# Fifteen of 32 score-row spreads by DMA and ScalarE in place of TensorE products

### Which function is being tuned?

```python
def layer0(x, adj, W_l, W_r, a):          # per head: additive scores, masked softmax
    Wh_l = leaky_relu((x @ W_l).reshape(B, H, N, d), 0.2)
    Wh_r = leaky_relu((x @ W_r).reshape(B, H, N, d), 0.2)
    e = Wh_l @ a + swapaxes(Wh_r @ a, 2, 3)
    att = softmax(where(adj > 0, e, NEG), axis=-1)
    return elu((att @ Wh_r).reshape(B, N, H * d))

def layer1(x, adj, W, a1, a2):
    h = einsum('bnf,hfo->bhno', x, W)
    s1, s2 = einsum('bhno,ho->bhn', h, a1), einsum('bhno,ho->bhn', h, a2)
    e = leaky_relu(s1[..., :, None] + s2[..., None, :], 0.2)
    att = softmax(where(adj > 0, e, NEG), axis=-1)
    h_prime = einsum('bhnm,bhmo->bhno', att, h)
    return transpose(h_prime, (0, 2, 1, 3)).reshape(B, N, H * d)

x = layernorm(x + layer0(x, adj, ...))    # x: 16 x 1024 x 512 float32, H = 8, d = 64
x = layernorm(x + layer1(x, adj, ...))    # adj: 16 x 1024 x 1024 int32
```

### What does the change do?

The even units, and unit 1, are spread as before. For the 15 odd units from 3 on, VectorE first copies the full rows of scores (8 heads by 512) from PSUM to SBUF beside its subtraction in `rows1_low`, a DMA saves them to memory (`save_rows`), a DMA per unit brings one row to all 128 partitions of one of two buffers (`load_row`), and ScalarE copies that buffer into the bank of PSUM where the product would have put it (`copy_row`). The buffers lie over the weights of the second layer, which are free once its projections are done; `kept` lies over buffers that are free at the time. The lists of all engines are changed to place the new pieces, and a few neighbours change places; the last two stores change theirs. The core of the diff, without the lists and the semaphores' declarations:

```diff
-        "store1": tiles,
+        "store1": tiles[:-2] + [(1, 7), (1, 6)],
...
-        "spread": units,
+        "spread": units[0:2] + units[2::2],
+        "copy_row": units[3::2],
+        "load_row": units[3::2],
+        "save_rows": [(b, half) for b in range(B) for half in range(2)],
...
+            row_buf = [shared.enter_context(nc.sbuf_tensor(f"row_buf{i}", [P, NH], F32)) for i in range(2)]
...
+        with ExitStack() as shared:
+            kept1 = shared.enter_context(nc.sbuf_tensor("kept1", [P, N], F32))
...
+        kept = [ev[EV - 1][:, :, :, :].rearrange("p i a c -> p (i a c)"), kept1[:, :]]
...
+            def save_rows(b, half):
+                sp.wait_ge(rows_kept, 2 * b + half + 1)
+                sp.dma_start(rows_d[b, :, half * NH:(half + 1) * NH], kept[b][0:H, half * NH:(half + 1) * NH]).then_inc(rows_saved[half], 16)
+
+            def load_row(b, n):
+                h, half, _ = unit(b, n)
+                k = (b * U + n) // 2 - 1
+                if k == 0:
+                    sp.wait_ge(projected, 2 * B * T)
+                sp.wait_ge(rows_saved[half], 16 * (b + 1))
+                if k - 1 > 0:
+                    sp.wait_ge(row_copied, k - 1)
+                sp.dma_start(row_buf[k % 2][:, :], rows_d[b, h:h + 1, half * NH:(half + 1) * NH].broadcast_to([P, NH])
+                             ).then_inc(row_loaded[k % 2], 16)
...
                     act.wait_ge(neg_a2_ready, b + 1)
+                    if m == 2:
+                        for saved in rows_saved:
+                            act.wait_ge(saved, 16)
...
+            def copy_row(b, n):
+                m = b * U + n
+                k = m // 2 - 1
+                act.wait_ge(row_loaded[k % 2], 16 * (k // 2 + 1))
+                act.wait_ge(gate_ready, m - 1)
+                act.activation(ps_b[1], row_buf[k % 2][:, :], ACT.Copy).then_inc(row_copied, 1)
...
             def rows1_low(b, half):
                 m = 2 * b + half
                 dve.wait_ge(s_rows_hi_ready, m + 1)
+                if half == 0:
+                    if b == 0:
+                        dve.wait_ge(aggregated, 2 * B * T)
+                        dve.wait_ge(narrow_ready, T)
+                        dve.wait_ge(elu_ready, B * T)
+                    else:
+                        dve.wait_ge(projected, 2 * B * T)
+                dve.tensor_scalar(kept[b][0:H, half * NH:(half + 1) * NH], ps_rows[b][0:H, :], 1.0, None, ALU.mult).then_inc(rows_kept, 1)
                 low = slice(32, 32 + H)
                 dve.tensor_tensor(s_rows[b][low, half, :], ps_rows[b][low, :],
                                   s_rows[b][low, half, :].bitcast(F32), ALU.subtract).then_inc(s_rows_ready, 1)
...
-                    dve.wait_ge(spread, m + 1)
+                    dve.wait_ge(*((row_copied, m // 2) if m % 2 and m > 1 else (spread, m + 1 if m < 2 else m // 2 + 2)))
```

In the lists, each `copy_row` stands between evictions of ScalarE. The list of the issuing engine, from the first new piece on:

```diff
-        "... load_x1*8 load_residual*4 store1*2 load_residual*2 "
-        "store1*2 load_residual*2 store1*12 "),
+        "... load_x1*8 save_rows load_residual*2 save_rows "
+        "load_residual*2 load_row*6 save_rows load_row*2 save_rows load_row*2 store1*2 load_residual*2 load_row store1*2 "
+        "load_residual*2 load_row store1 load_row store1 load_row store1 load_row store1*9 "),
```

More of the change, by code:

```diff
@@ L87 @@
         "load_w0 load_xt*2 load_w0*3 load_xt*4 load_w1 load_xt*10 load_rows*4 store_x1*4 load_rows*4 store_x1*4 "
-        "load_rows*4 load_x1*8 store_x1*4 load_rows*4 store_x1*4 load_x1*8 load_residual*4 store1*2 load_residual*2 "
-        "store1*2 load_residual*2 store1*12 "),
[3 rows of a table added]
 }
@@ L166, in streams, with program @@
         "spread_top1": batches,
-        "spread": units,
+        "spread": units[0:2] + units[2::2],
+        "copy_row": units[3::2],
+        "load_row": units[3::2],
+        "save_rows": [(b, half) for b in range(B) for half in range(2)],
         "sums1": [(b, (n, i)) for b, n in units for i in range(TH)],
     }
-def program(nc, xT, x, adjT, W_r, a, W, a1, a2, out, x1_d):
+def program(nc, xT, x, adjT, W_r, a, W, a1, a2, out, x1_d, rows_d):
     B, N, D = x.shape
@@ L377, in program @@
         spread = sem("spread")
+        rows_kept = sem("rows_kept")
+        rows_saved = [sem(f"rows_saved{half}") for half in range(2)]
+        row_loaded = [sem(f"row_loaded{i}") for i in range(2)]
+        row_copied = sem("row_copied")
         gate_ready = sem("gate_ready")
@@ L519, in norm1 @@
                              ).then_inc(stored[slot(b, t)], 16)
-            run("sync", {"load_w0": load_w0, "load_xt": load_xt, "load_w1": load_w1, "load_rows": load_rows,
+            def save_rows(b, half):
[11 more added lines that the diff above has]
+                             ).then_inc(row_loaded[k % 2], 16)
+            run("sync", {"save_rows": save_rows, "load_row": load_row,
+                 "load_w0": load_w0, "load_xt": load_xt, "load_w1": load_w1, "load_rows": load_rows,
                  "store_x1": store_x1, "load_x1": load_x1, "load_residual": load_residual, "store1": norm1})
@@ L524, in _ @@
                 sp.wait_ge(x1_stored[i], 16 * len(range(i, B * T, ROWS)))
-            for s in range(T + TH):
+            for half in range(2):
+                sp.wait_ge(rows_saved[half], 16 * B)
+            for s in [*range(TH, T + TH), 0, 1, slot(B - 1, T - 1), slot(B - 1, T - 2)]:
                 sp.wait_ge(stored[s], 16 * sum(slot(b, t) == s for b in range(B) for t in range(T)))
@@ L862, in divide1 @@
                 ins.then_inc(y_ready, 1)
-            run("scalar", {"load_adj": load_adj, "load_w0": load_w0, "split_x": split_x, "leaky": leaky, "split_w1": split_w1, "pick": pick_heads,
+            run("scalar", {"copy_row": copy_row, "load_adj": load_adj, "load_w0": load_w0, "split_x": split_x, "leaky": leaky, "split_w1": split_w1, "pick": pick_heads,
                  "turn_w1": turn_w1, "low_w1": low_w1, "spread_top0": weigh_start,
@@ L1346 @@
     x1_d = nc.dram_tensor("x1_scratch", (n, nodes, D), F32, kind="Internal").ap()
-    program(nc, *ins, out, x1_d)
+    rows_d = nc.dram_tensor("rows_scratch", (n, 8, nodes), F32, kind="Internal").ap()
+    program(nc, *ins, out, x1_d, rows_d)
     res = run_bass_kernel_spmd(nc, maps, core_ids=list(range(CORES)))
```

### What did one profiled run look like?

One profiled execution on the slowest core, in us unless ns is written; L12 is line 12 of the kernel. 1 busy time (PEld: TensorE's weight loads), 2 busy tenths in 40 slices (PEclk: granted clock), 3 DMA queues, 4 the chain that ended last, 5 costly groups with the idle time before them and its releaser, 6 DMA issues.

```text
span 388.1 us, 7919 instructions; the slowest of 8 cores (384.7 to 388.1 us)
## 1 busy us (share of the span) xinstructions
PE 372.3 (96%) x2827; PEld 358.8 (92%) x2827; DVE 305.5 (79%) x580; ACT 261.4 (67%) x737; POOL 264.1 (68%) x270
## 2 busy tenths in 40 slices
PE   7999999999999999999999999999999999999980
PEld 5787889999999998999999999999999999999980
DVE  2467779888868662337799899999999999998983
ACT  4455254065472754665667789789998888978994
POOL 2423378486826265543349899998998999988772
PEclk9989999999999989999999999999999999999995
DMA  8967947603368616312000000000000420000005
GB/s 205 222 186 202 260 125 217 206 11 110 108 190 252 208 57 174 101 54 56 0 3 2 3 0 3 0 2 3 1 2 29 135 57 27 30 29 27 3 29 189
DMA packets 19899, 34.11 MB, mean 88 GB/s; under 512 B 6034, under 2 KB 6034, under 8 KB 19860
## 3 DMA queue, kind: packets, MB, share of 16 engines
q1 hardware_dynamic: 17556, 25.21, 22.3%
q10 hardware_dynamic: 2304, 8.39, 7.9%
HBM read 25.20 MB, written 8.39 MB: 87 GB/s over the span
## 4 chain that ended last, share of the span: by engine, by line
PE 85%; DVE 9%; DMA 2%; issue 1%; POOL 1%; ACT 1%; SPq 0%; POOLq 0%; DVEq 0%; ACTq 0%
PE ps_four L1312 13%; PE ps_pair L1288 13%; PE ps_y L1312 13%; PE ps_y L1215 11%; DVE gate L1039 6%; PE ps_pair L1215 5%; PE ps_four L1163 4%; PE ps_four L1165 3%; PE ps_four L1164 3%; PE ps_y L1247 2%; PE ps_y L1246 2%; PE ps_y L1245 2%; PE ps_y L1239 2%; PE ps_y L1241 2%; PE ps_y L1240 2%; PE ps_four L1271 2%
## 5 line engine op out<-in xcount | busy, mean ns | idle before, releaser
L1039 DVE SCALAR_TENSOR_TENSOR gate<-ps_four,fac,at 128x512 fp32r<-128x512 f32 x256 | 171.9, 740 | 8.7 <-PE ps_y L1312 7.9
L1288 PE MATMUL ps_pair<-xs,at 128*128 128x260 f32 x512 | 72.4, 283 | 0.0
L1312 PE MATMUL ps_four<-xs,gate 128*128 128x260 f32 x512 | 68.4, 283 | 0.3 <-DVE gate L1039 0.3
L1312 PE MATMUL ps_y<-xs,gate 128*128 128x260 f32 x496 | 67.3, 282 | 0.0
L1288 PEld LDWEIGHTS ps_pair<-xs,at 128*128 128x128 f32 x512 | 66.8, 188 | 0.4
L1312 PEld LDWEIGHTS ps_four<-xs,gate 128*128 128x128 f32 x512 | 64.4, 188 | 0.7 <-DVE gate L1039 0.5
L1312 PEld LDWEIGHTS ps_y<-xs,gate 128*128 128x128 f32 x496 | 63.7, 188 | 0.5
L824 ACT ACTIVATE ax<-ps_pair,fac 128x130 f32<-128x130 f32 x128 | 40.5, 375 | 15.8 <-PE ps_pair L1288 15.7
L625 POOL TENSOR_TENSOR xs<-xw,xs 128x1040 fp32r<-128x1040 f32 x16 | 35.9, 2246 | 19.4 <-ACT xs L809 19.4
L642 POOL TENSOR_TENSOR ev<-ev,ax 128x520 f32<-128x520 f32 (+1 forms) x32 | 37.9, 1185 | 7.2 <-ACT ax L824 3.0
L639 POOL TENSOR_TENSOR ev<-ev 128x520 f32<-128x520 f32 (+1 forms) x32 | 34.9, 1091 | 2.6 <-ACT ev L845 2.6
(11 more groups left out here) (168 smaller groups left out, 834.5 us busy)
## 6 DMA issues: line engine op xcount, KB each, us to landing
hh<-adjT ACTq DMA_DIRECT2D x16, 512.0 KB, 4.6
x_res<-x_scratch SPq DMA_DIRECT2D x24, 256.0 KB, 4.1
hh<-xT SPq DMA_DIRECT2D x16, 256.0 KB, 4.5
x_res<-x SPq DMA_DIRECT2D x16, 256.0 KB, 5.4
x_scratch<-x_res SPq DMA_DIRECT2D x16, 256.0 KB, 2.2
out<-x_res SPq DMA_DIRECT2D x16, 256.0 KB, 2.1
x_res<-W_r SPq DMA_DIRECT2D x4, 256.0 KB, 6.6
x_res<-W SPq DMA_DIRECT2D x4, 256.0 KB, 5.8
```

The lines of the kernel that those rows point to most:

```text
L1039: ins = dve.scalar_tensor_tensor(out=gate[m % 2][:, u, :], in0=ps_b[m % 2], scalar=fac[b][:, 0, u, h:h + 1], in1=at32[:, u, half * NH:(hal ...
L1288: mm = pe.matmul(ps_ax[:, 0:4 * C], at32[:, u, c * P:(c + 1) * P], xs[:, s:s + 2, u, 2:4, :].rearrange("p s a c -> p s (a c)"), start=(u = ...
L1312: mm = pe.matmul(gated_sum(M)[:, 0:4 * C], gate[m % 2][:, u, i * P:(i + 1) * P], xs[:, (b * H + h) % Q, u, :, :].rearrange("p a c -> p (a ...
```

### How long did it take before?

| | before |
|---|---|
| measured, median of 3 | 389.49 us (388.7 to 390.28) |
| the profiled execution: its own time | 389.79 us |
| its span in the profile, slowest core | 388.1 us |
| TensorE busy | 372.3 us (96%) |
| VectorE busy | 305.5 us (79%) |
| ScalarE busy | 261.4 us (67%) |
| GpSimd busy | 264.1 us (68%) |

### What was predicted before the run?

TensorE was taken to bound the second layer for most of its time, VectorE's gates from about 275 to 306 us. Products -2.8, VectorE's copies +1.0 and ScalarE's +0.3 made -1.5 us: 388.0 us, range 385.4 to 391.0.

### Faster or slower?

Change in run time: +0.42%.

The changed kernel takes 391.02 us (median of 21 runs, 389.09 to 392.71) where the kernel before takes 388.94 us in the same comparison: a ratio of 1.0042, 95% interval 1.0029 to 1.0055. It is slower by about 1.6 to 2.1 us. A second comparison in another session gave 390.17 us against 387.60 us, ratio 1.0055 (1.0027 to 1.0082). Medians here are of all executions of a kernel, the ratios leave out the few (up to 422 us) in which the cores of one or both dies showed a lower granted clock.

What follows compares the result with a forecast made beforehand.

Steps and rivals of the forecast that it cites:

- What a spread takes on TensorE, 0.23 us: A spread is one 512-column product; its successor starts 0.23 us behind it, so 15 removed give at most 3.5 us.
- Of 3.5 us, 2.8 us come back, as TensorE bounds the layer outside 275 to 306 us: In the second layer about 12 of 15 removed spreads count, 2.8 us; from 275 to 306 us VectorE's gates set the chain.
- ScalarE's copies cost 0.3 us: 15 copies of 128x512 on ScalarE, 8.7 us in all; one or two from 270 to 290 us delay evictions, 0.3 us.
- VectorE's four copies of score rows cost 1.0 us: Four copies, 0.68 us each; the second batch's two fall in or near VectorE's stretch: up to 1.4 us, 1.0 counted.
- The loads have an idle stretch to themselves, so cost nothing: The DMA that brings a row has an almost idle stretch to itself; the sum has no term for it.
- The strongest way to the slower side: Copies in ScalarE's fixed queue hold evictions; a third to a half on the path, 391.5 us; over 0.5% slower: 0.19.

### Why was the prediction wrong?

The prediction was 388.0 us, 1.5 us faster; measured was 391.02 us against 388.94. Main cause: the 15 copies of 128x512 that ScalarE got stand in its fixed list ahead of evictions that TensorE waits for. Added alone to the kernel before, with every product left in place, they made it 0.38% slower (391.85 against 389.96 us) and the stretch from the first to the last product with gates 2.1 us longer, 194.6 us for 192.6 on the mean of the cores. The whole change made that stretch 194.5 us in one profile and 195.5 us in another. And what the copies cost was not paid for: the 15 removed products gave back only 0.8 us of their 3.2 us.

- **What a spread takes on TensorE, 0.23 us.** Right. With the 15 products done twice the stretch grew by 3.75 us, 0.25 us for each.
- **Of 3.5 us, 2.8 us come back, as TensorE bounds the layer outside 275 to 306 us.** This step failed. With the products removed and nothing in their place the stretch became 191.8 us, 0.8 us shorter, and the whole ratio was 0.9969. TensorE did set the pace, but others were right behind it: in the stretch TensorE's products shrank by 3.2 us and its waits grew by 2.2 us. The traces name VectorE's gates and ScalarE's evictions for a good half of that growth; what the many delays under 0.1 us wait for stays open. Whether another order of the engines' fixed lists would give back more was not run. I had read a TensorE busy all the time, and a chain of waits through it, as room on the other engines. They say which engine is last, not by how much: VectorE was busy 19.5 of 20 us and ScalarE 19.97 of 20 us from 270 to 290 us.
- **ScalarE's copies cost 0.3 us.** This step failed too, by about as much. The duration was right (0.58 us forecast, 0.61 us measured, 0.52 us of the queue each), the price was not: 1.7 to 2.7 us in the stretch, by three pairs of kernels that differ in the copies (from 192.8 to 194.5 us in the changed kernel, from 191.8 to 194.5 us in it without loads and VectorE's copies, from 192.6 to 194.6 us on the kernel before), and 0.3 to 0.6% of the time. It was counted only where ScalarE was full over 20 us. But the products without gates have a single bank: when they wait, their next group starts 0.14 us after the eviction ends, so that a copy ahead of an eviction can hold TensorE up where ScalarE is not full too. In the changed kernel TensorE waited 0.61 us behind one copy, and 0.44 us and 0.26 us in stretches where ScalarE was busy 18.3 and 16.6 of 20 us.
- **VectorE's four copies of score rows cost 1.0 us.** Not a fixed sum. They take 0.65 to 0.68 us each, as forecast. With them and all loads left out of the changed kernel the stretch stayed at 194.5 us; with ScalarE's copies gone as well, leaving them out made it 1.0 us shorter, 191.8 us for 192.8. What part of that is theirs and what the loads' was not separated.
- **The loads have an idle stretch to themselves, so cost nothing.** Nearly right for the mean beside ScalarE's copies, not without these and not for the slowest core. Leaving the loads and VectorE's copies out gave a ratio of 1.0031 where the change has 1.0042 and, in a second session, 1.0055; in the kernels without ScalarE's copies it was 0.9969 in place of 1.001. In the second session the slowest core lost 0.7 us more than the mean of the cores; one core stood 3.9 us for its residual, whose reload waits for the landing of a store. That the row loads lengthen that landing was not isolated.
- **What was left out of the sum.** The end of the program behind the gated products is 1.0 us shorter, 10.9 us for 11.9. The lists place the last norms and the last two stores otherwise: in the six profiles with the changed end it is 10.8 to 11.5 us on the mean of the cores, in the three with the end of before 11.7 to 12.0 us. No run changed the end alone. The stretch and the end together are 0.9 us longer than before in the first profile of the changed kernel and 1.8 us in the second, on the mean of the cores.

The strongest way to the slower side named this mechanism, copies holding up the evictions behind them, and put 391.5 us on it. That the number is so near is partly luck. It let a third to a half of 8.7 us (2.9 to 4.4 us) stand against 3.5 us from the products; measured were 1.7 to 2.7 us against 0.8 us. And no copy had idle time of ScalarE in front of it, so none waited for gates or for its row.

Two pages bear on this. The Trainium skill says in Perfetto Trace Analysis, Identifying the Most-Contended Engine, that the busy share of matmuls is not a good measure of TensorE's distance from its limit, and to use, with the arithmetic done, the busy share of the weight loads. Before the change both were full, 187.7 us and 186.3 us of the 188 us from 182 to 370 us, and neither told what a removed product gives back, 0.8 us of 3.2 us. The Trainium skill also says in TensorEngine Tiling (Array Packing), PSUM Bottleneck, that tiling speeds up TensorE and not the copies out of PSUM, which may then become the bottleneck. No run here tiles; but with products taken off TensorE and copies given to ScalarE, TensorE came to wait for the evictions out of PSUM here too, 0.6 us and less at a time in the first profile.

### What carries over to other kernels?

- An engine that is full and on the chain is the last one, not the only one. Before taking work off it, price the next engine: here one product more cost 0.25 us and one less gave 0.05 us. A run with the work just left out shows that ceiling before anything is built.
- Costs that end in the same waits do not add: the row loads with VectorE's copies cost 1.0 us in the stretch alone and nothing beside ScalarE's copies. Leave out one part at a time from both ends before a part is called free.
- Work moved to an engine with idle time is not free if the engine works through a fixed list: look at what stands behind the new piece and who waits for it. A copy with 3 us of room before its own reader can still cost its 0.5 us by what it holds up, and moved back by one to four places (some 2 us) two such copies made their own readers late (394.24 us).
- Where the slowest of eight cores is timed, compare the mean and the slowest: a wait that hits a few cores counts in full.

### What did the runs show of the hardware?

- From the end of an eviction by ScalarE (128x130 or 128x260) to the first product into the freed bank: 0.14 to 0.15 us, in every such wait on all cores. From the last gate of VectorE to the first product that reads it: 0.05 to 0.06 us.
- The first group of eight products after such a wait takes 0.07 to 0.11 us longer than the 0.96 us of the others, so each wait has a small tail. Short delays of that size, not all of them behind a wait that the rows show, were about 28 in the changed kernel and made about 2.1 us of the 5.6 us by which its groups were late in all.
- A row of 2 KB brought from memory to 128 partitions (256 KB landed) took 3.1 to 5.8 us from issue to landing, median 3.3 us, less than the 3.9 us (median) of a 256 KB load from x_scratch in the same profile.
